# Loads in smaller pieces, outer products on another engine, and moved pieces of work in a fused two-layer kernel

**Profiler page.** How to read it: one execution, slowest core, us unless ns; L and a number is a source line. 1 busy time by engine, 2 the same in 40 slices (tenths; PEclk the granted TensorE clock), 3 DMA queues, 4 the chain that set the end, 5 groups by cost and what they waited for, 6 DMA issues and landing times.

```text
span 348.5 us, 6957 instructions
## 1 busy us (share of the span) xinstructions
PE 326.9 (94%) x2596; PEld 317.6 (91%) x2596; DVE 216.7 (62%) x435; ACT 178.8 (51%) x284; POOL 207.6 (60%) x221
## 2 busy tenths in 40 slices
PE   0999999997899999999999999999899899999996
PEld 0788889986799999999999999999899899999996
DVE  3699999565432656987688664778268833522353
ACT  1569377351356249643676449563585325532222
POOL 3988689160985366927486667997585345323210
PEclk9999999999999999999999999999999999999999
DMA  7998999844532204220256652222021123031200
GB/s 206 377 415 281 192 184 191 172 133 156 202 116 68 62 0 99 64 60 32 65 155 182 194 163 55 62 63 51 27 61 32 54 56 84 23 93 40 52 30 32
DMA packets 26865, 39.95 MB, mean 115 GB/s; under 512 B 4112, under 2 KB 22480, under 8 KB 26832
## 3 DMA queue, kind: packets, MB, share of 16 engines
q1 hardware_dynamic: 25648, 32.93, 31.5%
q0 software_dynamic: 1152, 6.55, 9.9%
q10 hardware_dynamic: 32, 0.02, 0.0%
HBM read 38.12 MB, written 1.37 MB: 113 GB/s over the span
## 4 chain that ended last, share of the span: by engine, by line
PE 70%; DVE 9%; issue 8%; DMA 4%; POOL 4%; ACT 3%; SPq 1%; DVEq 0%; ACTq 0%; POOLq 0%
PE U L968 37%; PE DN L1001 22%; PE U L874 3%; PE U L876 2%; PE M L837 2%; PE U L877 2%; DMA gate_rows<-gts 2%; POOL av L558 2%; DVE oc L1128 2%; DMA small<-in_small 1%; PE M L921 1%; DVE prod L1121 1%; DVE bst L1149 1%; DVE sa L1282 1%; DVE sil L1234 1%
## 5 line engine op out<-in xcount | busy, mean ns | idle before, releaser
L968 PE MATMUL U<-xT_hi,w_hi 128*128 128x256 f32 x488 | 127.1, 283 | 0.0
L968 PE MATMUL U<-xT_hi,w_lo 128*128 128x256 f32 x488 | 125.2, 280 | 0.0
L567 POOL TENSOR_TENSOR hT_lo<-av,hT_hi 128x512 fp32r<-128x512 f32 x55 | 75.6, 1374 | 62.1 <-ACT hT_hi L782 62.0
L968 PE MATMUL U<-xT_lo,w_hi 128*128 128x256 f32 x488 | 96.7, 280 | 0.0
L968 PEld LDWEIGHTS U<-xT_hi,w_hi 128*128 128x128 f32 x488 | 92.0, 189 | 0.6
L968 PEld LDWEIGHTS U<-xT_hi,w_lo 128*128 128x128 f32 x488 | 92.1, 189 | 0.2
L968 PEld LDWEIGHTS U<-xT_lo,w_hi 128*128 128x128 f32 x488 | 74.3, 188 | 0.0
L782 ACT ACTIVATE hT_hi<-av 128x512 fp32r<-128x512 f32 x60 | 37.9, 632 | 61.6 <-PE DN L1001 59.5
L1234 DVE TENSOR_TENSOR sil<-G,U 128x512 f32<-128x512 f32 x44 | 30.1, 683 | 58.2 <-PE U L968 58.1
L1001 PE MATMUL DN<-w_hi,hT_hi 128*128 128x256 f32 (+1 forms) x248 | 64.0, 291 | 1.2 <-DVE xs L1249 1.2
L1001 PE MATMUL DN<-w_lo,hT_hi 128*128 128x256 f32 (+1 forms) x248 | 61.5, 281 | 0.0
(11 more groups left out here) (145 smaller groups left out, 471.4 us busy)
## 6 DMA issues: line engine op xcount, KB each, us to landing
G<-gate_rows SPq DMA_DIRECT2D x136, 64.0 KB, 2.1
w_raw<-in_w SPq DMA_DIRECT2D x8, 800.0 KB, 14.0
w_lo<-in_w POOLq DMA_DIRECT2D x8, 800.0 KB, 9.1
w_raw<-in_w SPq DMA_DIRECT2D x10, 512.0 KB, 4.3
G<-gate_rows SPq DMA_DIRECT2D x16, 128.0 KB, 3.2
xs<-in_x SPq DMA_DIRECT2D x2, 512.0 KB, 5.4
tz<-taps_with_d SPq DMA_DIRECT2D x1, 1024.0 KB, 9.1
ct<-in_ctx_t SPq DMA_DIRECT2D x4, 256.0 KB, 5.5
```

Source lines behind the costliest of these rows:

```text
L567: pool.tensor_tensor(hT_lo[:, q % 2], av[:, q % AVR], hT_hi[:, q % 2].bitcast(F32), ALU.subtract).then_inc(hT_lo_ok, 1)
L968: mm = pe.matmul(dst, w[:, col + t * step:col + t * step + P], xp[:, n % 2, t, :], start=(i == 0), stop=(i == len(parts) - 1))
```

**Timings so far.**

| what | value |
|---|---|
| time, median of 3 runs | 352.05 us (349.12 to 352.96) |
| the profiled execution's own time | 350.21 us |
| its span | 348.5 us |
| TensorE (PE) busy | 326.9 us, 94% |
| VectorE (DVE) busy | 216.7 us, 62% |
| ScalarE (ACT) busy | 178.8 us, 51% |
| GpSimd (POOL) busy | 207.6 us, 60% |
| load of `small`: issued, landed | 2.77 us, 7.86 us |
| first convolution on TensorE starts | 9.54 us |
| chain that ended last, shares | PE 70%, DVE 9%, issue 8%, DMA 4% |

**Computes.**

```python
# layer 0, mixing: per head h a long convolution along the 256 channels of outer products k_i * v_j of ctx with itself
kv = jnp.einsum('bhil,bhjl->bijhl', ctx_, ctx_)             # 16 heads, head_dim 8
out = causal_conv(kv, ssm_kernel) + kv * D[None, None, None, :, None]
out = jnp.einsum('bijhl,bhil->bjhl', out, layernorm(x)_)
x = x + tanh(g_xattn[0]) * out
x = x + tanh(g_ffn[0]) * moe0(layernorm(x))                 # 64 experts of width 32, top 6, a shared one
x = x + tanh(g_xattn[1]) * wkv(time_decay, time_first, layernorm(x), ctx)   # a recurrence over 128 steps
x = x + tanh(g_ffn[1]) * moe1(layernorm(x))                 # 8 experts of width 176, top 2, a shared one
```

**Modification.**

- x is loaded in three pieces (batches 0-1, 2-3, 4-7) in place of two halves; the statistics follow the pieces, and the third runs behind the fourth unit.
- D is loaded alone, ahead of the tap windows; the rest of `small` comes behind the ctx rows, and what VectorE makes of it (`setup`) runs behind the fourth unit.
- Both outer products of unit pair 0 are made by VectorE; GpSimd begins with the pow of the normalisation.
- TensorE turns the identity 30 times at the start, into a bank that is not read. The first turning of x stands ahead of unit 0 (was 2), the second ahead of unit 10 (was 6).
- The last units: 29 and 30 in step 4, 31 in step 5, between `sigmoid` and `best`. The two gating products of GpSimd (mask times scores) stand at a step of their own, "gating", one step earlier where this was step 7.
- In the last stages GpSimd does `rstd2` ahead of `rstd`, and `yT` at `Y_BEHIND` stands behind `down`.

```diff
-Z_DVE = ((0, 1),)
+Z_DVE = ((0, 0), (0, 1))
-Q_TURN = (2, 6)
+Q_TURN = (0, 10)
+WARM = 30
+Q_PIECES = ((0, 2), (2, 4), (4, 8))
-CONV_AT = {0: (23, 24), 1: (25,), 2: (26,), 3: (27, 28), 4: (29,), 5: (30, 31)}
+CONV_AT = {0: (23, 24), 1: (25,), 2: (26,), 3: (27, 28), 4: (29, 30), 5: (31,)}
-FIRST = {..., "places": 7, "weights": 8, "gT": 8}
+FIRST = {..., "places": 7, "weights": 8, "gT": 8, "gating": 6}
...
             sp.dma_start(padded[:], conv_pad).then_inc(pad_in, 16)
-            x_half(0)
+            x_piece(0)
+            x_piece(1)
+            sp.dma_start(small[:, S_D:SMALL], small_d[:, S_D:SMALL]).then_inc(d_in, 16)
             windows(0, 2, toep_in[0])
             sp.dma_start(cr0[:, 0], ctx_rev[:, 0, 0]).then_inc(ctx_in[0], 16)
-            sp.dma_start(small[:], small_d).then_inc(small_in, 16)
             sp.dma_start(cr0[:, 1], ctx_rev[:, 0, 1]).then_inc(ctx_in[1], 16)
             windows(2, 2, toep_in[1])
-            x_half(1)
+            sp.dma_start(small[:, 0:S_D], small_d[:, 0:S_D]).then_inc(small_in, 16)
+            x_piece(2)
...
-            z_of(0)
             rstd_q(0)
             rstd_q(1)
-            z_of(1)
-            z_of(2)
+            for v in range(1, 6):
+                z_of(v)
             rstd_q(2)
             rstd_q(3)
-            for v in range(3, 9):
+            for v in range(6, 9):
                 z_of(v)
...
+                if m > 1 and g == 0 and m - 2 == NPAIR - 1:
+                    rstd2(m - 2)
                 if 0 < m <= NPAIR and g == at["stats"] or (m, g) in Y_BEHIND:
                     rstd(m + 1)
                 if 0 <= p < 2 and g == rec["divided"]:
                     divided(p)
-                if m > 1 and g == 0 and m - 2 == NPAIR - 1:
-                    rstd2(m - 2)
...
-                if m < STEPS - 1 and g == at["places"]:
+                if m < STEPS - 1 and g == at["gating"]:
                     (gating0 if m + 1 < NPAIR else gating1)(m + 1)
...
             pe.wait_ge(const_ok, 5)
+            for i in range(WARM):
+                turn(M1[:, i % 4 * P:(i % 4 + 1) * P], ident[:])
...
-                if (m, g) in Y_BEHIND:
-                    yT(Y_BEHIND[m, g])
                 for k in CONV_AT.get(q, ()):
                     conv(k)
...
                 if q >= LAG and q != TURNED_AT:
                     down(q - LAG)
+                if (m, g) in Y_BEHIND:
+                    yT(Y_BEHIND[m, g])
...
             def patch(hp):
+                dve.wait_ge(d_in, 16)
                 dve.wait_ge(toep_in[hp], 16)
...
             stats_q(0)
-            dve.wait_ge(small_in, 16)
-            dve.tensor_scalar(nmax[:], fs, 0.0, -1.0, ALU.max, ALU.mult).then_inc(setup_dve, 1)
-            dve.tensor_scalar(umin[:], fs, 0.0, None, ALU.min).then_inc(setup_dve, 1)
-            dve.tensor_scalar(tdc[:], td, 80.0, None, ALU.min).then_inc(setup_dve, 1)
+            stats_q(1)
             dve.wait_ge(const_ok, 5)
             patch(0)
-            dve.wait_ge(ctx_in[1], 16)
-            outer(dve, 0, 1, z_dve)
+            for t in range(NT):
+                dve.wait_ge(ctx_in[t], 16)
+                outer(dve, 0, t, z_dve)
             patch(1)
-            stats_q(1)
+            def setup():
+                ...
             for k in range(HALF):
                 unit(k)
+                if k == 3:
+                    setup()
+                    stats_q(2)
...
-                    if q == 5 and i == 0:
+                    if q == 5:
                         sigmoid(1)
+                    unit(k)
+                    if q == 5:
                         best(sc, TOP0, E0, route_at(1) + 2)
                         chosen0(1)
-                    unit(k)
```

More of the change, by code:

```diff
@@ L145 @@
 HIGH0_AT = {0: (5,), 1: (6,), 2: (7,)}
[L148 to L151, removed]
+FIRST = {"stats": 2, "norm": 4, "logits": 5, "best": None, "chosen": None, "places": 7, "weights": 8, "gT": 8, "gating": 6}
+LATER = {"stats": 0, "norm": 2, "logits": 3, "best": 4, "chosen": 5, "places": 6, "weights": 7, "gT": 8, "gating": 6}
+LAYER1 = {"stats": 0, "norm": 2, "logits": 3, "best": 4, "chosen": 4, "places": 5, "weights": 9, "gT": 6, "gating": 5}
+LAYER1_LATE = {"norm": 3, "logits": 4, "best": 4, "chosen": 4, "places": 5, "weights": 9, "gT": 6, "gating": 5}
 WKV0 = {"kT": 0, "values": 1, "scan_b": 1, "scan_a": 2, "inv0": 3, "inv1": 6, "divided": 7, "y": 8, "stats2": 7}
@@ L339, in build @@
         ctx_in = [sem(f"ctx_in{i}") for i in range(3)]
-        x_in = [sem(f"x_in{i}") for i in range(2)]
-        small_in, out_done = sem("small_in"), sem("out_done")
+        x_in = [sem(f"x_in{i}") for i in range(len(Q_PIECES))]
+        small_in, d_in, out_done = sem("small_in"), sem("d_in"), sem("out_done")
         ct_in = [sem(f"ct_in{i}") for i in range(2)]
@@ L403, in windows, with x_piece @@
                 sp.dma_start(tz[:, first:first + n], src).then_inc(signal, 16)
-            def x_half(i):
-                half = slice(i * HB, (i + 1) * HB)
-                sp.dma_start(xs[:, half], x[half].rearrange("b r c -> r b c")).then_inc(x_in[i], 16)
+            def x_piece(i):
+                part = slice(*Q_PIECES[i])
+                sp.dma_start(xs[:, part], x[part].rearrange("b r c -> r b c")).then_inc(x_in[i], 16)
             sp.dma_start(padded[:], conv_pad).then_inc(pad_in, 16)
-            x_half(0)
+            x_piece(0)
+            x_piece(1)
+            sp.dma_start(small[:, S_D:SMALL], small_d[:, S_D:SMALL]).then_inc(d_in, 16)
             windows(0, 2, toep_in[0])
             sp.dma_start(cr0[:, 0], ctx_rev[:, 0, 0]).then_inc(ctx_in[0], 16)
-            sp.dma_start(small[:], small_d).then_inc(small_in, 16)
             sp.dma_start(cr0[:, 1], ctx_rev[:, 0, 1]).then_inc(ctx_in[1], 16)
             windows(2, 2, toep_in[1])
-            x_half(1)
+            sp.dma_start(small[:, 0:S_D], small_d[:, 0:S_D]).then_inc(small_in, 16)
+            x_piece(2)
             sp.wait_ge(taps_out, 16)
@@ L529, in rstd_q @@
                 at = slice(TB * p, TB * (p + 1))
-                pool.wait_ge(qvar_ok, 2 * (p // 2 + 1))
+                pool.wait_ge(qvar_ok, 2 * (min(p, len(Q_PIECES) - 1) + 1))
                 pool.tensor_tensor(rsq[:, at], veq[:, at], nhalf[:, at], ALU.pow).then_inc(qrstd_ok, 1)
@@ L701, in _ @@
                 q_normed(b)
+            for b in range(HB):
+                q_turned(b)
             act.wait_ge(small_in, 16)
@@ L707, in _ @@
             act.activation(dc[:], etd[:], ACT.Exp, scale=-1.0).then_inc(setup_act, 1)
-            for b in range(HB):
-                q_turned(b)
             for b in range(HB, B):
@@ L1077, in stats_q @@
             def stats_q(i):
-                half = range(i * HB, (i + 1) * HB)
+                first, end = Q_PIECES[i]
                 dve.wait_ge(x_in[i], 16)
-                for b in half:
+                for b in range(first, end):
                     dve.bn_stats(bstq[:, b, :], xs[:, b, :]).then_inc(qstep, 1)
-                dve.wait_ge(qstep, (2 * i + 1) * HB)
+                dve.wait_ge(qstep, first + end)
                 dve.sem_inc(passed_dve, 1)
-                for b in half:
+                for b in range(first, end):
                     dve.bn_aggr(mvq[:, b, :], bstq[:, b, :]).then_inc(qstep, 1)
-                dve.wait_ge(qstep, (2 * i + 2) * HB)
+                dve.wait_ge(qstep, 2 * end)
                 dve.sem_inc(passed_dve, 1)
[L1088 to L1091, removed]
+                dve.tensor_scalar(veq[:, first:end], mvq[:, first:end, 1], LN_EPS, None, ALU.add).then_inc(qvar_ok, 1)
+                dve.tensor_scalar(negmq[:, first:end], mvq[:, first:end, 0], -1.0, None, ALU.mult).then_inc(qvar_ok, 1)
             def patch(hp):
+                dve.wait_ge(d_in, 16)
                 dve.wait_ge(toep_in[hp], 16)
@@ L1099, in _ @@
             stats_q(0)
-            dve.wait_ge(small_in, 16)
-            dve.tensor_scalar(nmax[:], fs, 0.0, -1.0, ALU.max, ALU.mult).then_inc(setup_dve, 1)
-            dve.tensor_scalar(umin[:], fs, 0.0, None, ALU.min).then_inc(setup_dve, 1)
-            dve.tensor_scalar(tdc[:], td, 80.0, None, ALU.min).then_inc(setup_dve, 1)
+            stats_q(1)
             dve.wait_ge(const_ok, 5)
             patch(0)
-            dve.wait_ge(ctx_in[1], 16)
-            outer(dve, 0, 1, z_dve)
+            for t in range(NT):
+                dve.wait_ge(ctx_in[t], 16)
+                outer(dve, 0, t, z_dve)
             patch(1)
-            stats_q(1)
+            def setup():
+                dve.wait_ge(small_in, 16)
+                dve.tensor_scalar(nmax[:], fs, 0.0, -1.0, ALU.max, ALU.mult).then_inc(setup_dve, 1)
+                dve.tensor_scalar(umin[:], fs, 0.0, None, ALU.min).then_inc(setup_dve, 1)
+                dve.tensor_scalar(tdc[:], td, 80.0, None, ALU.min).then_inc(setup_dve, 1)
             def multiplied(k):
```

**Effect.** Faster: a run takes 2.8% less time than it did.

The changed kernel takes 340.91 us (median of 6 runs, 340.1 to 342.16) against 351.43 us for the kernel before (6 runs, 349.12 to 352.96). The ratio is 0.9716, with a 95% interval of 0.9687 to 0.9745: 2.8% faster, about 10.5 us. The profiled execution took 340.87 us, its span is 338.8 us against 348.5 us before.

The account below looks back on a forecast made before the run. TensorE was taken to bound the kernel nearly everywhere, busy 326.9 of 348.5 us. Gains of 2.8 us at the start and 4.7 us later, 7.5 us together, gave 344.5 us, range 341 to 349.

Parts of the forecast that it names:

- The last units and the gating: Later waits of TensorE: 2.2 us off the 3.0 us wait for sums, 1.0 off the 1.5 us wait for gates.
- GpSimd's order and the turning of y: Later waits: about 1.2 of the 1.3 us wait for normed rows, some 0.3 us from turning behind `down`.
- The start: First units: fast matmul pace 2.2 us, overlapped turning of x some 0.9, VectorE giving back about 0.3; sum 2.8 us.
- the slow pace of the first matmuls: From 9.54 to about 14 us: if identity turnings fill idle time, 4.5 us of work halve, 2.2 us saved.
- VectorE's share: At the start: VectorE, busy 20.25 of 23 us, takes the third piece's statistics and gives back about 0.3 us.
- The strongest way to the other side: VectorE falls behind TensorE's four banks, start loses 3 us; late mask delays gates, cancelling other gains: 353 us.

**Why the prediction was right in direction and too small in size.**

The prediction was 344.5 us, 341 to 349; the measured 340.91 us is 0.1 us under the lower bound, 3.6 us under the likeliest value. It forecast a faster kernel and named the right stretches, but three terms of its sum were mis-sized, one too large and two too small.

- **The main cause** of the gain is that TensorE, which bounds the kernel, no longer stands still in two places far behind the start. The kernel before with only the late moves (last units, gating step, GpSimd's order, the turning of y) took 342.45 us against 351.19 us for the kernel before measured beside it: 8.7 us, where the whole change gains 10.5 us. TensorE's idle time between 61 and 95 us fell from 4.55 to 0.09 us, and between 240 and 275 us from 3.08 to 0.12 us.

- **The last units and the gating** were forecast at 3.2 us (2.2 of the 3.0 us wait for the sums, 1.0 of the 1.5 us wait for the gates). Both waits went almost wholly: between 68 and 100 us the traces of before and after move apart by 5.0 us, and the kernel before with this part alone had a span 4.7 us shorter (343.8 against 348.5 us) and a time of 345.53 against 351.71 us. The forecast left part of each wait standing, and hardly anything of them stayed: the sums ended 0.6 us before TensorE came to turn them, and the mask, put behind unit 31, was ready 7.8 us before its gates were turned (77.9 and 85.69 us). The mask itself became shorter, 0.23 in place of 1.30 us; before it ran beside a GpSimd product, now it doesn't.

- **GpSimd's order and the turning of y** were forecast at 1.5 us: 1.2 of a wait of 1.3 us for the normed rows, and 0.3 us for the turning. With this part alone 3.3 us were gained behind 240 us. The step that failed was to count that one wait and 0.3 us. TensorE had three waits there, 0.56 us for y at 243 us, 1.30 us for the normed rows at 249 us and 1.23 us for the add into xs at 274 us, 3.1 us in total; the third was not in the sum and the first was taken at half. They hang together: GpSimd's order made ScalarE stand 6.48 us idle for the second normalisation, ScalarE's next silu and VectorE's product (4.74 us idle) came late with it, and so did VectorE's add. With the two moves only 0.25 us of the three is left. How much each move does alone was not run.

- **The start** was forecast at 2.8 us and is worth 1.5 us in the changed kernel (342.45 us without it, 340.91 with it). That the slow pace of the first matmuls would go was right: 0.59 in place of 1.06 us for two, and without the identity turnings the kernel took 342.21 us, 1.3 us more. So nearly all of the start's worth is the turnings. The step that failed is VectorE's share, "gives back about 0.3 us". By the traces VectorE begins its products 3.6 us earlier (12.64 in place of 16.23 us) but comes to its first add into xs only 1.3 us earlier (37.02 in place of 38.36 us), so 2.3 us are given back. Setup and the third piece's statistics stop its products for 3.5 us among the first units (16.86 to 20.34 us), where before the statistics of the second half ran while VectorE had to wait for its first product anyway. Its two products and two patches also took 2.13 and 2.17 us in place of 1.36 (twice 0.68) and 0.61 us, while GpSimd ran products beside them. VectorE is busy 22.71 of the 23 us behind 14 us, so it, and no longer TensorE, ends the first sixteen units. This is read from the traces; no kernel was run with setup or statistics elsewhere. One result does not fit the 1.5 us: on the kernel before, the start alone took 347.88 us against 351.71 us, 3.8 us less, of which its trace shows 1.2 us at the first add. Where the rest comes from stays open; the wait for the last sums and the clock, which both vary there, can have a share.

- **The clock** was not in the forecast. The kernel before shows a mean granted clock of 0.995 in 15 of the 28 executions beside the experiments, with a median span of 350.0 us; the other 13, at 1.0, have 348.6 us. The changed kernel and the three others without the wait for the last sums (3 us in the profile of before) show 0.999 or 1.0 in all of 20 executions; the two others in which nothing was done about the wait (2.2 and 1.7 us in their profiles) show 0.995 in 4 of 12. If it is the wait that does it, it explains 0.75 us on average (15 of 28 times 1.4 us), which is about the gap between the 9.7 us of the profiles and the 10.5 us of the medians. This link is supported by the counts but not shown by an intervention: 16 turnings put into the wait, with 1.36 us of it still idle behind them, left 3 of 12 executions at 0.995 and the time unchanged (350.77 against 351.19 us). Another reason for the lower clock is not excluded.

The strongest way to the other side, 353 us by VectorE falling behind and a late mask, did not happen. Its first half did in part: VectorE paces the first sixteen units, and that took away some of the gain and brought no loss. The mask was not late.

**What to carry to other kernels.**

On a kernel whose bounding engine is busy 94% of the span, look up each of its few waits and then the queue of the engine that it waits for: an instruction that stands in that queue behind another one's late input, though its own input is ready, delays all that hangs on the queue. Such a delay comes back as several waits in the list, some far behind the first, and a forecast has to add them all (here 0.6, 1.3 and 1.2 us, of which 1.5 us were forecast and 3.3 us gained, by the swap and one moved turning together). Work moved off the bounding engine, or to an engine with idle time, is free only where that idle time lies; the statistics of the second half of x took 2.5 us and were free ahead of VectorE's first product, but took 2.5 us of its time among the products. Filling TensorE's idle start with work that nobody reads brings its fast pace to the first real matmuls, and is worth what the next engine lets through.

**What the runs showed of the hardware.**

- **VectorE beside GpSimd.** In the changed kernel VectorE's patch (128x128, fp32, two inputs in SBUF) took 346 to 1124 ns for one, where in the kernel before its four took 340 to 350 ns; the slow ones lie at 10.55 us, under GpSimd's eight products (8.52 to 17.75 us). Products that read PSUM, and sums, kept their 0.68 us under the same GpSimd load. The Trainium skill, GPSIMD Engine Reference, section Specifications, says that GpSimd shares its SBUF interfaces with VectorE and contends with VectorE instructions that have two SBUF inputs. The trace agrees for the patches.

- **The clock record at the start.** In the kernel before the first matmuls take 1.06 us for two at 11.38 us and 0.59 us at 16.66 us, while the granted clock of the stretch from 9.5 to 14 us is printed as 1.00. Here the slow pace at the start has to be read from the durations; a fall in the record was found only in the middle of a run (0.55 and 0.59 in 2 us windows, behind a 2.2 us wait of TensorE for the last sums, in the profile of the kernel before with the start of the change alone). The Trainium skill, TensorE: Matmul & The Clock Gate, section Why this matters for your kernels, advises against long idle gaps of TensorE between bursts of matmuls, as it goes back to half its clock. That same profile agrees. The kernel before shows a mean of 0.995 in 15 of 28 executions and 1.0 in 13, so if the wait is the cause, it ends so only in some of them.

- **Left open.** The kernel before has spans from 346.5 to 350.3 us in executions that all show a clock of 1.0. The wait for the last sums was 1.7 us in one profile and 2.96 us in another with the same instructions up to there, which is a part of it. The rest was not followed.
